# Longer batches in an attention pass, and an earlier order of down products and routing weights in a mixture-of-experts feed-forward

**Trace summary.** The page is one execution under the profiler, slowest core; times in us unless marked ns, Lnnn a source line. Parts: engine busy times, 40 slices in busy tenths (PEclk is TensorE's granted clock), DMA queues, the critical chain, the costliest instruction groups (busy, mean ns, idle before and its releaser), DMA issues. The chain is left out here.

```text
span 320.1 us, 5089 instructions; the slowest of 8 cores (312.5 to 320.1 us)
## 1 busy us (share of the span) xinstructions
PE 298.2 (93%) x1806; PEld 233.7 (73%) x1806; DVE 182.8 (57%) x388; ACT 115.6 (36%) x281; POOL 91.8 (29%) x124
## 2 busy tenths in 40 slices
PE   7969899999989988999989999999999999899994
PEld 6748689998879967787637665665654654799993
DVE  2267546215441045799977878888693957364201
ACT  2393842211111026243437553453245442332200
POOL 1000000052853030745413662563265000000290
PEclk9977999999999999999979999999999999999998
DMA  3878879569999608910000000000000000170500
GB/s 97 241 235 288 268 199 317 136 194 254 282 322 316 201 17 243 323 49 2 1 0 2 0 0 0 3 0 2 0 2 2 0 0 2 42 254 4 205 2 26
DMA packets 19433, 36.26 MB, mean 113 GB/s; under 512 B 6582, under 2 KB 11280, under 8 KB 19152
## 3 DMA queue, kind: packets, MB, share of 16 engines
q1 hardware_dynamic: 19408, 35.93, 36.9%
HBM read 35.67 MB, written 0.24 MB: 112 GB/s over the span
## 5 line engine op out<-in xcount | busy, mean ns | idle before, releaser
L1331 ACT ACTIVATE wa<-psum 128x400 f32<-128x400 f32 (+1 forms) x96 | 45.3, 502 | 50.8 <-PE psum L1224 48.1
L854 POOL TENSOR_TENSOR m_hidden<-m_hidden,m_wide 128x200 f32<-128x200 f32 x48 | 29.7, 654 | 101.4 <-DMA m_wide<-route 94.2
L1381 DVE TENSOR_REDUCE a_nmax<-psum 128x1 f32<-128x482 f32 (+3 forms) x78 | 49.1, 650 | 14.7 <-PE psum L1191 14.5
L822 PE MATMUL psum<-xnT,w_expert 128*128 128x200 f32 x288 | 52.1, 335 | 2.9 <-DMA w_expert<-in_experts 2.9
L822 PEld LDWEIGHTS psum<-xnT,w_expert 128*128 128x128 f32 x288 | 48.6, 190 | 4.5 <-DMA w_expert<-in_experts 3.8
L848 DVE TENSOR_TENSOR m_hidden<-m_sg,psum 128x200 f32<-128x200 f32 x52 | 18.8, 361 | 47.8 <-ACT m_sg L843 47.5
L1398 POOL TENSOR_TENSOR a_acc<-a_acc,wa 128x400 f32<-128x400 f32 (+1 forms) x30 | 35.8, 1195 | 28.5 <-ACT wa L1331 26.8
L843 ACT ACTIVATE m_sg<-psum 128x200 f32<-128x200 f32 x52 | 17.3, 337 | 65.6 <-PE psum L822 65.6
L1236 PE MATMUL psum<-wa,kv 128*64 128x400 f32 (+1 forms) x192 | 38.1, 514 | 0.0
L1223 PE MATMUL psum<-a_qA,a_kHH 128*128 128x400 f32 (+1 forms) x96 | 36.4, 380 | 0.1
L1398 DVE TENSOR_TENSOR a_acc<-a_acc,wa 128x400 f32<-128x400 f32 (+3 forms) x40 | 31.4, 784 | 7.8 <-ACT wa L1331 7.0
(11 more groups left out here) (157 smaller groups left out, 353.6 us busy)
## 6 DMA issues: line engine op xcount, KB each, us to landing
w_expert<-in_experts SPq DMA_DIRECT2D x36, 384.0 KB, 9.7
m_w_expert<-in_experts SPq DMA_DIRECT2D x16, 384.0 KB, 6.6
m_wide<-route SPq DMA_DIRECT2D x6, 800.0 KB, 8.0
wvo<-in_wvo SPq DMA_DIRECT2D x1, 2560.0 KB, 13.5
a_wqk<-in_wqk SPq DMA_DIRECT2D x4, 512.0 KB, 9.3
a_wr<-in_wr SPq DMA_DIRECT2D x1, 1024.0 KB, 12.0
wa<-in_wqk SPq DMA_DIRECT2D x1, 960.0 KB, 15.1
rk_rope<-in_rope_k SPq DMA_DIRECT2D x1, 768.0 KB, 11.4
```

Of the source, the lines that this page charges most:

```text
L822: last = nc.tensor.matmul(P[:, s, half * T:(half + 1) * T], w[n % RING][:, c:c + FF], k.xnT[:, kt, :], start=(kt == 0), stop=(kt == KT - 1))
L854: nc.gpsimd.tensor_tensor(hidden[m % HIDDEN][:], hidden[m % HIDDEN][:], wide[:, e, :], ALU.mult).then_inc(weighed, 1)
L1331: nc.scalar.activation(pt[j % PT][0:m, s % 2, :], slot_tile(s), ACT.Exp).then_inc(exped, 1)
L1381: nc.vector.tensor_reduce(of_part(nmax, i), part_tile(i), AX.X, ALU.max, negate=True).then_inc(part_max, 1)
```

**Old kernel.**

| what | before |
|---|---|
| time, median of 3 runs | 320.73 us (320.53 to 320.8) |
| time of the profiled execution | 322.16 us |
| its span, slowest core | 320.1 us |
| TensorE busy (matmul) | 298.2 us, 93% |
| VectorE busy | 182.8 us, 57% |
| ScalarE busy | 115.6 us, 36% |
| GpSimd busy | 91.8 us, 29% |
| layer 0's feed-forward, about | 70 to 115 us in its second half |
| second pass, about | 160 to 267 us |
| TensorE busy from 180 to 195 us | 15.00 of 15 us |
| layer 1's feed-forward, about | 277 to 316 us |

**Reference program.**

```python
x = x + tanh(g_xattn[0]) * L0_xattn(layernorm(x), ctx)      # 16 heads, keys 100
x = x + tanh(g_ffn[0])   * L0_moe(layernorm(x))             # 32 experts, 8 chosen, 2 shared parts
x = x + tanh(g_xattn[1]) * L1_xattn(layernorm(x), ctx)      # 16 heads of 100 queries, 1444 keys, latent width 64
x = x + tanh(g_ffn[1])   * L1_moe(layernorm(x))             # 16 experts, 4 chosen, 2 shared parts
# L1_xattn, the heart of it
scores = einsum('bhsr,bhlr->bhsl', q_r, k_r)
attn   = softmax(scores)
ctx_c  = einsum('bhsl,bld->bhsd', attn, kv_r)
# a feed-forward, with every expert computed for every token
act    = silu(hidden @ gate_w[n]) * (hidden @ up_w[n])      # width 128
routed = sum over n of (act * weight[:, n]) @ down_w[n]
```

**Change tried.** Three things. In both feed-forwards the down products start at the same tile as before, but go two at a time until they stand 6 tiles behind. The first two spreads of routing weights are issued at once, and each later one three loads sooner. In the second pass a batch has 8 slots instead of 4, with 9 rooms for pairs of exponentials instead of 6 (the added ones in memory that is free by then); the parts leave out slots 8 to 12 of each unit after the first, and the denominators, inverses and projections of a unit move to later slots.

```diff
--- before.py
+++ after.py
@@ -777,11 +777,12 @@
 
     nc, P = k.nc, k.psum
     ALL, LAG, TURN_AT = n_exp + SHARED, 15, 12
+    CLOSE = 6
     GU = 4 * FF
     SLOTS, SLOT0 = 6, 2
     HIDDEN, SILUS = LAG + 2, 3
     WEIGH_AHEAD = 3
-    WIDE, LOADS_PER_SPREAD = 8, 3
+    WIDE, LOADS_PER_SPREAD, SPREAD_FIRST = 8, 3, 2
     RING = k.weights.RING
     finished, k.used = k.used, []
 
@@ -866,17 +867,23 @@
                 sp.dma_start(wide[:, i * WIDE:(i + 1) * WIDE, :],
                              k.dram["route"][i * WIDE:(i + 1) * WIDE, :].partition_broadcast(128)).then_inc(wide_in[i], 16)
 
-            spread_weights(0)
+            for i in range(min(SPREAD_FIRST, n_exp // WIDE)):
+                spread_weights(i)
             for n in range(RING, ALL):
                 done(sp, downed, n - RING)
                 k.weights.load(sp, tag, n_exp, n)
-                if (n - RING) % LOADS_PER_SPREAD == LOADS_PER_SPREAD - 1 and (n - RING) // LOADS_PER_SPREAD + 1 < n_exp // WIDE:
-                    spread_weights((n - RING) // LOADS_PER_SPREAD + 1)
-            for i in range(min(1 + max(ALL - RING, 0) // LOADS_PER_SPREAD, n_exp // WIDE), n_exp // WIDE):
-                spread_weights(i)
+                if (n - RING) % LOADS_PER_SPREAD == LOADS_PER_SPREAD - 1 and (n - RING) // LOADS_PER_SPREAD + SPREAD_FIRST < n_exp // WIDE:
+                    spread_weights((n - RING) // LOADS_PER_SPREAD + SPREAD_FIRST)
             if after_loads:
                 after_loads(sp)
                 load_head_weights(k, sp, k.wa)
+
+        def downs_until(n):
+
+            return max(0, min(2 * (n + 1 - LAG), n + 1 - CLOSE))
+
+        def downs_with(n):
+            return range(downs_until(n - 1), downs_until(n))
 
         def tensor(pe):
             routing.logits(pe)
@@ -886,9 +893,9 @@
                 gates_and_ups(pe, n)
                 if n == 0:
                     routing.turn_logits(pe)
-                if n >= LAG:
-                    down(pe, n - LAG)
-            for m in range(ALL - LAG, ALL):
+                for m in downs_with(n):
+                    down(pe, m)
+            for m in range(downs_until(ALL - 1), ALL):
                 down(pe, m)
             pe.wait_ge(y_kept, KT)
             for b in range(NB):
@@ -950,7 +957,7 @@
     SLOTS = 2 * NKT
     NSLOT = UNITS * SLOTS
     SLOT_BANKS = (4, 5, 3)
-    PT, BATCH = 6, 4
+    PT, BATCH = 9, 8
     KEY_BANKS = (NKT + 3) // 4
     SPLIT = (HQ // 2 + 127) // 128
 
@@ -990,10 +997,10 @@
 
     LAST_MAX = SLOTS * (UNITS - 1) - 8
     by_slot = [[] for _ in range(NSLOT + 8)]
-    PARTS_FROM = 0
+    with_parts = [s for s in range(0, LAST_MAX) if s < SLOTS or not 8 <= s % SLOTS < 13]
 
     def slot_of(i):
-        return PARTS_FROM + (i - AHEAD_PARTS) * (LAST_MAX - PARTS_FROM) // (len(parts) - AHEAD_PARTS)
+        return with_parts[(i - AHEAD_PARTS) * len(with_parts) // (len(parts) - AHEAD_PARTS)]
 
     for i in range(AHEAD_PARTS, first_part[UNITS]):
         by_slot[slot_of(i)] += [("part", i), ("max", i)]
@@ -1001,20 +1008,21 @@
         at = slot_of(first_part[u + 1] - 1) + 1
         by_slot[at].append(("largest", u))
         by_slot[at + 2] += [("turn_shift", u), ("keep_shift", u)]
-    INVERT_AT, CHUNKS = 3, 4
-    PROJECT_AT = (SLOTS + 9, 9, 12, 3)
+    INVERT_AT, CHUNKS = 9, 4
+    PROJECT_AT = (SLOTS + 15, 15, 15, 3)
     for j in range(NSLOT // 2):
         by_slot[2 * j + 2].append(("sum", j))
     for u in range(UNITS):
         last = u == UNITS - 1
-        by_slot[SLOTS * (u + 1) + INVERT_AT - last].append(("den", u))
+        by_slot[SLOTS * (u + 1) + (2 if last else INVERT_AT)].append(("den", u))
         for n in range(CHUNKS):
-            by_slot[SLOTS * (u + 1) + INVERT_AT + (-1 if last else n // 4)].append(("invert", CHUNKS * u + n))
+            at = SLOTS * (u + 1) + (2 if last else INVERT_AT + n * 0)
+            by_slot[at].append(("invert", CHUNKS * u + n))
             if last or n == CHUNKS - 1:
-                by_slot[SLOTS * (u + 1) + INVERT_AT + (-1 if last else n // 4)].append(("keep", u * CHUNKS + n))
+                by_slot[at].append(("keep", u * CHUNKS + n))
         by_slot[SLOTS * (u + 1) + PROJECT_AT[u]].append(("project", u))
         if u % 2:
-            by_slot[SLOTS * (u + 1) + (7 if last else 11)].append(("add", u // 2))
+            by_slot[SLOTS * (u + 1) + (7 if last else 17)].append(("add", u // 2))
 
     with ExitStack() as st:
         def sb(name, shape, dt=F32):
@@ -1032,7 +1040,8 @@
         kHH, kL = sb("kHH", [128, NB, KW], F32R), sb("kL", [DC + 1, NB, KW], F32R)
 
         wa_flat = wa[:].rearrange("p t n -> p (t n)")
-        pt = [wa_flat[:, i * 2 * CH:(i + 1) * 2 * CH].rearrange("p (u n) -> p u n", u=2) for i in range(PT)]
+        pt_rooms = [wa_flat[:, n * CH:(n + 2) * CH] for n in range(0, 14, 2)] + [wvo[:, n * CH:(n + 2) * CH] for n in (0, 2, 4, 10)]
+        pt = [room.rearrange("p (u n) -> p u n", u=2) for room in pt_rooms[:PT]]
         cc = [wvo[:, (6 + 2 * b) * CH:(8 + 2 * b) * CH].rearrange("p (i n) -> p i n", i=2) for b in range(NB)]
         nmax, nm = sb("nmax", [128, NB, NT, PARTS]), sb("nm", [128, NB, NT])
         acc = [sb(f"acc{i}", [128, 2, CH]) for i in range(2)]
```

**After the run.** Faster: a run takes 0.85% less time than it did.

The kernel takes 318.53 us (median), against 321.02 us for the kernel before in the same series: a ratio of 0.9915 with a 95% interval of 0.9894 to 0.9936, or 2.7 us less (2.0 to 3.4). The medians count all runs; the ratio leaves out those in which one half of the chip ran at a lower clock (up to 362 us) or that were over 1.5% above the fastest.

What follows compares the result with a forecast made beforehand. TensorE was taken to bound every stage touched, its work unchanged, only waits and switching between products changing. Terms: -2.9 + 0.5 + 0.4 - 2.4 + 1.0 = -3.4 us, so 317.3 us, range 315.2 to 319.6.

Steps and rivals of the forecast that it cites:

- Returns between kv products: Second pass: entering kv products and the first score after them cost 0.2 us per batch; twelve of 24 batches vanish, 2.4 us.
- new waits: Second pass: longer score runs lean harder on three PSUM banks, ScalarE and, at row maxima, VectorE; 1.0 us given back.
- Loads of expert weights: Layer 0's feed-forward: TensorE's 2.9 us of waits for tiles queued behind spreads all go; loads released faster, one more spread ahead.
- The first weighted down: Layer 0's feed-forward: due near 66.55 us, while GpSimd begins weighing at 66.46 and needs 0.57 per tile; wait about 0.5 us.
- Layer 1's feed-forward: No load to wait for; first weighted down due near 302.6 us against weighing from 302.35; loses about 0.4 us.
- The way to the other side: Second spread delays the first some 2.5 us; VectorE's maxima stall six score runs about 1 us each; 322.5 us; slower 0.09.

**Why the prediction was right, and where it wasn't.**

The forecast was 3.4 us less and the kernel takes 2.7 us less (2.0 to 3.4), within the range. That the sum came so near is in part luck: the first feed-forward was forecast to gain 2.4 us and gains 1.3 in the mean of the cores, the second pass was forecast to gain 1.4 and gains 2.0, half of it from a source that stood in no term.

The main cause of the gain is the second pass of layer 1, which takes 96.4 us and took 98.4, on every core alike. With the second pass changed alone the kernel was 1.1% faster (ratio 0.9892, interval 0.9848 to 0.9936); with the feed-forwards changed alone no difference could be measured (0.9983, 0.9938 to 1.0027). About half of the 2.0 us comes with the batches of eight slots, the other half with the new places of the parts (products for the row maxima) and of a unit's closing steps.

- Returns between kv products (exponentials times kv) and scores. The forecast was 0.2 us a batch, 2.4 us for twelve, less 1.0 us of new waits. Direction and mechanism held, both sizes were too small: twelve batches fewer take away 3.6 us, 0.3 us each, since the steps into kv products, the kv runs themselves and the first scores all get shorter. The longer score runs give 2.5 us back: 1.6 at VectorE's row maxima, about 0.5, as far as can be told, at the three banks that ScalarE empties, and about 0.45 in a wait that the forecast didn't name, for the transfer of the last unit's row maxima (0.44 to 0.48 us on every core; none with batches of four). With batches of four slots put back, the pass lost only 1.0 us. The kv products use 64 columns of the array and the scores 128, and there and back costs the 0.3 us. The Trainium skill, "TensorEngine Tiling (Array Packing)", section "Key Properties", says that a change of tiling mode drains TensorE. No run here shows whether that is the cause: the two products differ in type, too (fp32 and fp32r in the kernel), and a part of 64 columns between two scores of 128 costs no such step (0.18 us into it and 0.22 out of it, as with 128 columns).
- The new places. The forecast gave them nothing. This step failed: with only the places changed, four slots and six rooms kept, the second pass took 97.3 us, 1.0 less than before, and 0.73 us of that is the wait of TensorE at the turning of the last unit's row maxima, which VectorE now has ready 2 us ahead. The longer batches bring a wait of about this size back, at an earlier turning. The new places were listed as what longer batches need, but they are half of the gain. Whether the parts or the closing steps of a unit bring it was not run apart. With batches of four the added rooms bring nothing (97.4 us with them).
- Loads of expert weights. A load waits until a down product frees its place, and shares a queue with the spreads, the transfers that bring the routing weights of eight experts back from DRAM. All waits for loads were to go, 2.9 us, and all went; but 2.9 us was the slowest core's, and the mean of the cores is 1.82 (0.5 to 2.9). Two reasons were given, tiles freed sooner and spreads out sooner. The first is enough: with downs two at a time and the spreads as before, no core waits. With the spreads sooner and downs one at a time, 0.69 us remain in the mean.
- The first weighted down. A wait of 0.5 us was forecast and the mean is 0.92 (0 to 1.9). The price assumed that the first spread lands as before. With two spreads issued at once the first landed after 6.4 us in the mean, before 5.2, and with one issued first, and downs still catching up, after 4.8. That kernel's layer 0 feed-forward took 71.3 us, against 72.3 and, in two more kernels with both spreads first, 71.9 and 72.2: the earlier spreads, which the loads did not need, cost 0.6 to 1.0 us.
- Layer 1's feed-forward. A loss of 0.4 us was forecast. It loses nothing on five cores and 0.7 to 1.2 us on three, 0.35 in the mean: the spread lands 4.5 to 6.6 us after its issue; at 5.3 us TensorE doesn't wait, at 6.0 it does. The size came out right in the mean, but not as a loss of every core: the time of the weighing was read on the slowest core alone, and it scatters. So does the tail: with batches of four put back, one core's spread landed after 8.6 us and its stage took 4.9 us longer.
- The stage between, layer 1's first pass, stood in no term. It took 0.5 us longer in the mean, because the clock fell to 1.2 GHz on five cores and not four, and on three of them sooner (53.7 to 53.9 us where the longest before took 53.1). Whether the change causes that is not settled.
- The way to the other side. Both of its steps happened, at a smaller size: the first spread landed 1.2 us later, not 2.5, and the maxima cost 1.6 us in all, not 6. The 322.5 us given for it doesn't follow from its own terms: 2.5 and six times 1 us on top of the forecast 317.3 would be 325.8.

**What to carry to other kernels.**

When one change carries a size and the places that go with it, price the places too: they can be half of the effect, and one run with the size put back tells them apart. Price a wait by all cores and not by the slowest one's page, and when a consumer is moved earlier, look at how far its producer's transfer scatters from core to core. When two edits aim at one wait, run each without the other: here one of them was enough, and the other cost 0.6 to 1.0 us. Merging batches saves the crossings in full only while the engines that empty the longer run keep pace; here 2.5 of 3.6 us went back to waits for VectorE, ScalarE and one transfer.

**What the runs showed of the hardware.**

In layer 0 a spread of 800 KB landed later when a second was issued right behind it on the same queue: after 5.7 to 6.4 us in the mean of the cores in four kernels (single cores 4.4 to 7.5), against 4.8 to 5.5 in four that issue one first (4.3 to 6.6). In layer 1, where two go out together in every kernel, the first landed after 4.7 to 5.5 us. Why the layers differ is open.

The clock's fall in layer 1's first pass differs from core to core within one execution. TensorE was busy 2.47 of 4.00 us in the same stretch on two cores; on one the granted clock was then 0.50 for 4 us, on the other 1.00, and the stage took 53.64 and 51.54 us. Without the fall the stage takes 51.6 us in every kernel. It took more than 52 us on 12 of 24 cores in three profiles with the feed-forward of before, on 24 of 32 in four with downs two at a time, and on 5 of 8 with the earlier spreads alone. With one profile of each, whether the earlier end of the feed-forward makes the fall likelier is left open.
